# Loading, norming and counting the first weight chunk in halves, in a fused cross-attention and FFN kernel

## The chip, the cores and the metric

One Trainium2 chip, 8 cores, one program on each with its own batch element. The metric is the time of the slowest core in microseconds.

## What is computed

```python
x = x + xattn(layernorm(x), ctx, mask)       # 32 query heads, 8 KV heads of 128, RMS norm of q and k
x = x + ffn(layernorm(x))                    # w1, w2: 1376x512, w3: 512x1376
# ffn: every weight is first quantized to 16 codes and back, in blocks of 64:
absmax = max(|flat|); n = flat / where(absmax == 0, 1, absmax)
bounds = (CODE[:-1] + CODE[1:]) * 0.5
w = CODE[searchsorted(bounds, n)] * absmax
h = silu(x @ w1.T) * (x @ w2.T); out = h @ w3.T
```

Per core x is 128x512 and the context 128x512. Every core quantizes all of the FFN's weights for itself; this is most of the work.

## The kernel before, in words

**Chunks.** The FFN's weights come as 17 chunks: 0 to 10 are tiles of w1 and w2 (128 rows of each, 1024 columns), 11 to 16 are pieces of w3 (576 to 1024 columns). A chunk is loaded (L440), DVE takes the largest magnitude of each block of 64 (absmax, L840), replaces zeros (safe, L847), takes the reciprocal (rmax, L853), and DVE or ACT multiplies by it (norm, L859 or L670). Then one of two ways leads from the normed value to the code:

- *Mask lane* (chunks 0, 4, 6, 3, 5, 9, 2, 7, 14 in this order). Fifteen bounds go as one alone and seven pairs. The mask of the one is made by DVE (mask_of_one, L866). For each pair ACT applies a clipped linear map whose rounding to int16 counts how many of the two bounds lie below (count_mask, L685), and DVE turns counts into the bit pattern of an fp16 mask (mask_of_pair, L874). PE adds each mask, times a scaled identity, into a PSUM bank for each half of the chunk (add_mask, L484): one product for the mask of one, two for each pair. The two banks are then multiplied by the block's magnitude (scale_dve, L884, or scale_act, L696). Masks and counts have rings of 4 buffers each.
- *Chain lane* (chunks 1, 12, 13, 8, 10, 11, 15, 16). ACT counts the pairs likewise (count_chain, L709), and DVE turns them into terms and adds them up in 15 steps (chain, L898 to L942).

PE turns the finished chunk (turn_w12, L468; turn_w3, L590) and ACT stores it as w12T or w3T (L715, L722).

**Attention.** Slabs of 1 MB hold the projections: k0, k1, v0, v1, then q and o by groups. Three buffers in a ring take them. project_kv (L500) multiplies the context with slabs 0 to 3, in four quarters each; the first slab is loaded as four quarters of 256 KB (L448), each with its own semaphore. From the K products ACT takes squares (L733), DVE adds epsilon (add_eps_k, L947), POOL takes the inverse root (root_k, L1078), DVE applies it (norm_k, L955), PE turns the result (turn_k, L468), and ACT stores it as kT times the norm weights wqk (store_k, L743). wqk is the product of the two small norm weights, made by key_weight on DVE (L961, L963). The layer norm of x is layer_norm on DVE in three steps (L972, L975 and L977, L982), with its root on POOL (root_x), then turn_x on PE and store_x on ACT.

**Order.** Every operation has a tick in the table AT, and each engine runs its own operations in the order of their ticks; between engines there are semaphores only. Hence an instruction that waits holds up all behind it on its engine. SP issues the loads in the order of the list LOADS (L145), from L442 on, one after another; from slab 3 and from the sixth chunk of w1 and w2 on it waits for a buffer to come free. At the start ACT makes the 15 scaled identities (L660), once POOL has made the identity.

The order around the change, before: SP issues the two small norm weights, chunk 0, x, chunks 11 and 4, the context, the first quarter of slab 0, chunk 1, the second quarter, chunk 6, the third and the fourth, chunk 5, slab 1, the mask, slab 2. PE does masks 0 to 2 of chunk 0, the first quarter of K, masks 3 to 5, the second quarter, masks 6 and 7, the last two quarters, and then turns the first half of chunk 0, which ACT stores as w12T. Later ticks run on from there: the second K slab, turn_k, the V slabs, turn_x, queries.

Of the kernel before, what the change touches and what calls it, by code (L numbers as in the profile page):

```python
# [130 lines left out]
for _g in range(G):  # L131
# [11 lines left out]
NF_RING, MASK_RING, COUNT_RING, CHAIN_RING, CODE_BANKS = 5, 4, 4, 4, 3  # L143
TERM_STEP = [0, 1, 2, 4, 5, 8, 9]
LOADS = [('small', 0), ('chunk', 0), ('x', 0), ('chunk', 11), ('chunk', 4), ('ctx', 0), ('first_slab', 0), ('chunk', 1),  # L145
         ('first_slab', 1), ('chunk', 6), ('first_slab', 2), ('first_slab', 3), ('chunk', 5), ('slab', 1),
         ('mask', 0), ('slab', 2), ('slab', 3), ('chunk', 3), ('slab', 4), ('chunk', 14), ('chunk', 16),
         ('slab', 5), ('chunk', 13), ('slab', 6), ('chunk', 15), ('chunk', 12), ('slab', 7), ('chunk', 8),
         ('slab', 8), ('chunk', 2), ('chunk', 9), ('slab', 9), ('slab', 10), ('slab', 11), ('slab', 12),
         ('chunk', 10), ('chunk', 7), ('slab', 13), ('slab', 14), ('slab', 15), ('slab', 16), ('slab', 17),  # L150
         ('slab', 18), ('slab', 19)]
AT = {
    "absmax": [2, 38, 304, 119, 22, 70, 62, 436, 238, 310, 412, 9, 208, 176, 145, 204, 156],
    "add_attention": [684],
    "add_eps_k": [87, 114],
    "add_eps_q": [196, 231, 261, 366, 419, 479, 525, 603],
    "add_mask": [[14, 19, 23, 32, 35, 39, 46, 50], [63, 64, 67, 73, 80, 98, 101, 105], [124, 126, 152, 157, 160, 165, 182, 186],
        [214, 216, 223, 228, 248, 253, 260, 270], [297, 299, 301, 305, 323, 355, 357, 363], [409, 415, 417, 427,
        430, 468, 472, 474], [520, 530, 532, 536, 546, 553, 591, 595], [612, 615, 636, 638, 643, 649, 652, 658],
        [681, 685, 690, 697, 702, 706, 707, 713]],  # L160
    "chain": [[88, 93, 99, 104, 109, 112, 115, 123, 132, 137, 180, 184, 245, 251, 257], [263, 268, 271, 283, 291, 296, 298,
        331, 341, 344, 348, 353, 359, 367, 380], [384, 386, 394, 399, 402, 405, 406, 443, 449, 458, 462, 466,
        470, 489, 495], [499, 502, 504, 511, 517, 519, 523, 529, 540, 545, 548, 555, 561, 568, 574], [577, 579,
        583, 589, 593, 596, 599, 613, 621, 628, 633, 637, 646, 655, 660], [671, 674, 676, 679, 696, 700, 704,
        710, 714, 716, 719, 722, 725, 728, 732], [735, 738, 739, 744, 748, 751, 754, 758, 761, 763, 766, 770,
        776, 778, 781], [784, 785, 787, 793, 796, 797, 799, 803, 804, 806, 807, 809, 811, 813, 815]],
    "copy_oT": [265, 327, 379, 445, 497, 556, 614, 661],
    "copy_pT": [252, 312, 364, 431, 483, 544, 600, 651],
    "copy_q": [185, 215, 250, 358, 411, 471, 515, 592],
    "copy_qT": [194, 262, 321, 372, 438, 492, 554, 607],  # L170
    "copy_v": [127, 163],
    "count_chain": [[58, 61, 68, 72, 92, 96, 103], [234, 239, 242, 246, 269, 275, 278], [302, 306, 350, 354, 392, 396, 400], [456,
        460, 467, 476, 505, 509, 512], [528, 531, 547, 550, 584, 588, 601], [609, 618, 629, 632, 677, 682, 688],
        [712, 717, 733, 736, 740, 746, 749], [752, 755, 764, 767, 786, 789, 792]],
    "count_mask": [[10, 12, 15, 21, 24, 29, 34], [37, 40, 45, 51, 53, 84, 86], [100, 130, 142, 144, 148, 153, 158], [167, 171,
        175, 178, 181, 199, 203], [259, 284, 288, 308, 315, 322, 328], [332, 335, 338, 342, 368, 374, 382],
        [429, 434, 440, 446, 485, 494, 501], [539, 560, 563, 566, 569, 623, 639], [644, 648, 653, 657, 662, 665,
        673]],
    "down": [[791, 794, 800], [802, 805, 808], [810, 812, 814], [816, 822, 823]],
    "exp": [227, 294, 346, 403, 464, 522, 576, 635],  # L180
    "gate_or_up": [[[718, 721, 723, 726], [727, 731, 734, 737]], [[None, None, None, None, 741, 745, 750, 753], [None, None, None,
        None, 756, 760, 765, 768]], [[None, None, None, None, None, None, None, None, 772, 775, 777], [None,
        None, None, None, None, None, None, None, 779, 782, 783]]],
    "hidden": [742, 774, 790],
    "key_weight": [1],
    "layer_norm": [[3, 5, 13], [687, 691, 708]],
    "mask_of_one": [11, 44, 97, 172, 255, 347, 439, 552, 650],
    "mask_of_pair": [[17, 20, 25, 28, 31, 36, 42], [48, 54, 55, 66, 76, 91, 95], [108, 139, 149, 151, 155, 159, 168], [174, 190,
        197, 225, 226, 232, 235], [266, 289, 293, 316, 324, 329, 337], [362, 365, 377, 421, 426, 432, 433],
        [477, 480, 488, 526, 534, 538, 543], [559, 598, 611, 619, 620, 641, 645], [654, 659, 669, 689, 692, 698,  # L190
        703]],
    "max_scores": [219, 287, 340, 395, 461, 514, 571, 630],
    "norm_act": [None, None, None, None, None, None, None, None, [387, 422, 450, 453], None, None, [192, 207, 211, 573], None,
        None, None, [693, 701, 705, 709]],
    "norm_dve": [8, 49, 319, 141, 33, 83, 79, 451, None, 325, 428, None, 229, 191, 162, None, 170],
    "norm_k": [102, 128],
    "norm_p": [241, 307, 356, 416, 475, 535, 586, 642],
    "one_over_sum": [237, 303, 352, 410, 469, 533, 582, 640],
    "project": [[279, 282, 286, 290], [333, 336, 339, 343], [390, 393, 398, 401], [452, 454, 457, 459], [513, 516, 521, 524],
        [564, 567, 570, 572], [624, 627, 631, 634], [663, 668, 672, 678]],  # L200
    "project_kv": [[26, 41, 52, 56], [82, 85, 90, 94], [106, 113, 117, 120], [134, 140, 143, 147]],
    "queries": [[169, 173, 177, 179], [193, 195, 206, 209], [230, 236, 240, 243], [326, 345, 349, 351], [375, 381, 404, 407],
        [441, 444, 463, 465], [496, 498, 508, 510], [557, 575, 580, 585]],
    "rmax": [6, 47, 313, 135, 30, 78, 74, 448, 249, 318, 424, 18, 224, 189, 154, 222, 166],
    "root_k": [89, 116],
    "root_q": [198, 233, 264, 369, 423, 481, 527, 606],
    "root_x": [7, 694],
    "safe": [4, 43, 309, 131, 27, 75, 69, 442, 244, 314, 420, 16, 217, 183, 150, 218, 161],
    "scale_act": [None, [111, 121], None, None, None, None, None, None, [720, 724]],
# [40 lines left out]
def build(nc, x, ctxT, mask, slabs, qnw, knw, wff, out):  # L250
    es = ExitStack()
    with es:
# [99 lines left out]

        def chunk_cols(c):
            return CHUNK if c < TILES else BLK * W3_BLOCKS[c - TILES]

        def chunk_ap(c):

            if c < TILES:
# [786 lines left out]
```

## Time and profile before

| | us |
|---|---|
| median of 3 runs | 221.73 |
| lowest, highest | 221.44, 258.38 |
| the profiled execution's own time | 221.86 |
| its span (slowest core, 3) | 220.0 |
| spans of the 8 cores | 217.1 to 220.0 |

The span runs from the first to the last instruction of a core; the execution's own time also holds what lies around it. The page and the trace are of core 3 where nothing else is said. TensorE's granted clock is 1.00 of full speed on that core throughout. Engines: PE the matrix engine, PEld its weight loads, DVE the vector, ACT the scalar engine, SPq the queue from which SP issues the loads.

### The profile page before, as it was taken

The numbers are of one execution on the slowest core, as the hardware profiler recorded it, in microseconds if no ns is written. First come the engines' busy times: TensorE is split into PE (matmuls) and PEld (weight loads), VectorE is DVE, ScalarE is ACT, GpSimd is POOL, SyncE is SP. The second block draws the span as 40 slices with busy tenths as digits, with TensorE's granted clock in tenths as the row PEclk, the third lists the DMA queues.
The fourth block names the chain that finished last, engine by engine and source line by source line (L and its number), as shares of the span: only waits on it lengthen the run. The fifth ranks groups of instructions, "written<-read, shape, count | busy, mean of one in ns | idle before, by whom it ended". The sixth has DMA issues, their size and how long they took to land.

```text
span 220.0 us, 3160 instructions; the slowest of 8 cores (217.1 to 220.0 us)
## 1 busy us (share of the span) xinstructions
PE 198.4 (90%) x986; PEld 119.0 (54%) x986; DVE 200.8 (91%) x355; ACT 192.8 (88%) x437; POOL 16.7 (8%) x19
## 2 busy tenths in 40 slices
PE   0049899999999997999999999999899999999993
PEld 0014354544654653555555464545454557999993
DVE  0498889999999999999999999989999999899980
ACT  7079699999999999999999999999999999993501
POOL 1000002300201200011020201200100010000000
PEclk9999999999999999999999999999999999999999
DMA  4999994887861069183790730654000000000001
GB/s 58 258 182 296 315 311 153 304 286 254 280 248 67 0 198 305 72 265 119 219 326 27 231 155 0 168 215 191 0 3 0 1 0 3 1 3 0 0 3 48
DMA packets 7024, 30.61 MB, mean 139 GB/s; under 512 B 992, under 2 KB 1632, under 8 KB 4576
## 3 DMA queue, kind: packets, MB, share of 16 engines
q1 hardware_dynamic: 7008, 30.41, 43.3%
q8 instruction: 8, 0.13, 0.2%
q14 instruction: 8, 0.07, 0.1%
HBM read 30.15 MB, written 0.26 MB: 138 GB/s over the span
## 4 chain that ended last, share of the span: by engine, by line
ACT 42%; PE 36%; DMA 11%; issue 6%; SPq 3%; DVE 1%; ACTq 0%
ACT mask_counts L685 12%; DMA slab<-in_slabs 11%; ACT chain_counts L709 9%; PE attn_ps L562 6%; PE proj_ps L524 6%; ACT w12T L715 4%; ACT w_nat L670 4%; ACT sq_sb L733 4%; PE proj_ps L604 3%; PE attn_ps L619 3%; PE s_ps L604 3%; PE turn_ps L604 3%; PE code_ps L484 3%; ACT s_sb L778 3%; PE s_ps L543 2%
## 5 line engine op out<-in xcount | busy, mean ns | idle before, releaser
L484 PE MATMUL code_ps<-masks,ident_s 128*128 128x512 f16 x270 | 65.9, 388 | 13.9 <-DVE masks L866 13.9
L685 ACT ACTIVATE mask_counts<-w_nat 128x1024 int16<-128x1024 f32 x63 | 64.4, 1092 | 7.1 <-DVE w_nat L859 7.1
L709 ACT ACTIVATE chain_counts<-w_nat 128x1024 int16<-128x1024 f32 (+2 forms) x56 | 53.6, 1022 | 1.8 <-DVE pos L898 1.2
L484 PEld LDWEIGHTS code_ps<-masks,ident_s 128*128 128x128 f16 x270 | 26.6, 99 | 48.5 <-issue 24.3
L524 PE MATMUL proj_ps<-slab,xT 128*128 128x512 f32 x64 | 30.3, 595 | 0.5 <-DMA slab<-in_slabs 0.4
L562 PE MATMUL attn_ps<-slab,ctx_sb 128*128 128x512 f32 x64 | 29.7, 594 | 0.2 <-ACT ctx_sb L790 0.2
L874 DVE TENSOR_SCALAR masks<-mask_counts 128x1024 int16<-128x1024 int16 x63 | 26.0, 417 | 2.1 <-PE code_ps L484 1.8
L898 DVE TENSOR_SCALAR term<-chain_counts 128x1024 f32<-128x1024 int16 (+2 forms) x40 | 24.9, 644 | 0.0
L1078 POOL TENSOR_TENSOR rq<-ssq,minus_half 128x4 f32<-128x4 f32 x10 | 14.5, 1448 | 131.7 <-DVE ssq L951 105.4
L840 DVE TENSOR_REDUCE amax<-w_nat 128x16 f32<-128x1024 f32 (+2 forms) x17 | 19.8, 1170 | 4.1 <-DMA w_nat<-in_wff 4.1
L524 PEld LDWEIGHTS proj_ps<-slab,xT 128*128 128x128 f32 x64 | 11.5, 190 | 12.2 <-issue 10.6
L562 PEld LDWEIGHTS attn_ps<-slab,ctx_sb 128*128 128x128 f32 x64 | 11.3, 190 | 10.3 <-issue 10.2
L859 DVE TENSOR_TENSOR w_nat<-w_nat,rmax 128x1024 f32<-128x1024 f32 (+2 forms) x14 | 16.3, 1172 | 0.0
L715 ACT ACTIVATE w12T<-wT_ps 128x512 f32<-128x512 f32 x22 | 14.3, 652 | 2.2 <-PE wT_ps L468 2.1
L468 PEld LDWEIGHTS wT_ps<-ident,w_nat 128*128 128x128 f32 x88 | 10.6, 141 | 8.4 <-issue 4.9
L468 PE MATMUL wT_ps<-ident,w_nat 128*128 128x128 f32 x88 | 13.3, 274 | 0.5 <-DVE w_nat L884 0.5
L778 ACT ACTIVATE s_sb<-s_sb,nmax 128x128 f32<-128x128 f32 x32 | 12.8, 452 | 0.1
L670 ACT ACTIVATE w_nat<-w_nat,rmax 128x64 f32<-128x64 f32 x46 | 12.2, 371 | 0.0
L543 PEld LDWEIGHTS s_ps<-kT,qT_sb 128*128 128x128 f32 x64 | 8.4, 191 | 3.2 <-issue 2.5
L992 DVE SCALAR_TENSOR_TENSOR s_sb<-s_ps,rq,mask_sb 128x128 f32<-128x128 f32 x32 | 9.0, 347 | 1.1 <-PE s_ps L543 0.9
L733 ACT ACTIVATE sq_sb<-proj_ps 128x128 f32<-128x128 f32 x36 | 9.8, 327 | 0.0
L942 DVE TENSOR_TENSOR w_nat<-w_nat,safe 128x1024 f32<-128x1024 f32 (+2 forms) x8 | 9.1, 1138 | 0.1
(91 smaller groups left out, 322.3 us busy)
## 6 DMA issues: line engine op xcount, KB each, us to landing
slab<-in_slabs SPq DMA_DIRECT2D x19, 1024.0 KB, 7.0
w_nat<-in_wff SPq DMA_DIRECT2D x13, 512.0 KB, 7.7
w_nat<-in_wff SPq DMA_DIRECT2D x3, 480.0 KB, 8.6
slab<-in_slabs SPq DMA_DIRECT2D x4, 256.0 KB, 15.7
w_nat<-in_wff SPq DMA_DIRECT2D x1, 288.0 KB, 8.5
x_sb<-in_x SPq DMA_DIRECT2D x1, 256.0 KB, 7.1
ctx_sb<-in_ctxT SPq DMA_DIRECT2D x1, 256.0 KB, 11.1
out<-slab SPq DMA_DIRECT2D x1, 256.0 KB, 2.0
```

Of the source, the lines that this page charges most:

```text
L468: mm = pe.transpose(bank[0:cols, k * rows:(k + 1) * rows], src[k], ident[0:rows, 0:rows])
L484: mm = pe.matmul(code_bank(a, h)[:, 0:hi - lo], ident_s[:, s, :], masks[:, n % MASK_RING, lo:hi], start=(i == 0), stop=(i == MASKS - 1 and ...
L524: mm = pe.matmul(proj_ps[:, :], xT[:, k, :], w[:, k, :], start=(k == 0), stop=(k == KT - 1))
L562: mm = pe.matmul(attn_ps[:, :], oT_sb[:, j * P:(j + 1) * P], w[:, j, :], start=(g == 0 and j == 0), stop=(g == G - 1 and j == J - 1))
L604: mm = pe.matmul(ffn_ps[item % 3][:, i * P:(i + 1) * P], w12T[:, m, k, t * P:(t + 1) * P], xT[:, k, :], start=(k == 0), stop=(k == KT - 1))
L670: ins = act.activation(w[:, b * BLK:(b + 1) * BLK], w[:, b * BLK:(b + 1) * BLK], ACT.Copy, scale=rmax[:, c, b:b + 1])
L685: act.activation(mask_counts[:, n % COUNT_RING, 0:chunk_cols(c)], chunk_ap(c), ACT.Relu, bias=bias, scale=scale)\
L709: act.activation(chain_counts[:, n % CHAIN_RING, 0:chunk_cols(c)], chunk_ap(c), ACT.Relu, bias=bias, scale=scale)\
L715: act.activation(w12T[:, m, :, c * P:(c + 1) * P], heads(wT_bank(order)[:, :]), ACT.Copy).then_inc(w_stored, 1)
L840: dve.tensor_reduce(amax[:, c, 0:chunk_cols(c) // BLK], blocks(chunk_ap(c)), AX.X, ALU.max, apply_absolute_value=True).then_inc(amax_done, 1)
L874: dve.tensor_scalar(masks[:, n % MASK_RING, 0:cols].bitcast(I16), mask_counts[:, m % COUNT_RING, 0:cols], float(MASK_PAIRS[p][2]), float(M ...
L898: return dve.tensor_scalar(to, chain_counts[:, n % CHAIN_RING, 0:cols], a, b, ALU.mult, ALU.max if a < 0 else ALU.min)
```

## The change

Chunk 0 is loaded as two halves of 512 columns, with a semaphore of its own for the first. norm_half on DVE takes absmax, safe, rmax, norm and the mask of one of the first half; count_half on ACT counts its first three pairs, pair_half on DVE makes their masks, and add_half on PE adds the first four masks into the first bank. absmax, safe, rmax, norm, and the mask of one and the first three pairs of chunk 0 then work on the second half only; pairs four to seven take the whole chunk as before. In LOADS the half goes first, x and the two small loads move behind slab 1, ahead of the mask. key_weight and layer_norm of x move back in DVE's order to where norm_k of the first K slab is: after chain step 2 of chunk 1 come layer_norm steps 1 and 2, norm_k(0), chain step 3, key_weight, layer_norm step 3. On POOL root_x comes after root_k(0). On PE the first quarter of K moves from behind mask 2 to behind mask 5, the second from behind mask 5 to behind mask 6. All later orders are the same as before, on every engine (ticks are 11 higher). Further additions are without effect here: adding by DMA is built for chain steps that the empty ADD_BY_DMA lists, and the waits on `chained` in chain are named by step, with more exact counts.

```diff
+FIRST = 0
+HALF_PASSES = 3
+ADD_BY_DMA = ()
-LOADS = [('small', 0), ('chunk', 0), ('x', 0), ('chunk', 11), ('chunk', 4), ('ctx', 0), ('first_slab', 0), ('chunk', 1),
-         ('first_slab', 1), ('chunk', 6), ('first_slab', 2), ('first_slab', 3), ('chunk', 5), ('slab', 1),
-         ('mask', 0), ('slab', 2), ('slab', 3), ('chunk', 3), ('slab', 4), ('chunk', 14), ('chunk', 16),
+LOADS = [('half', 0), ('chunk', 0), ('chunk', 11), ('chunk', 4), ('ctx', 0), ('first_slab', 0), ('chunk', 1),
+         ('first_slab', 1), ('chunk', 6), ('first_slab', 2), ('first_slab', 3), ('chunk', 5), ('slab', 1), ('x',
+         0), ('small', 0), ('mask', 0), ('slab', 2), ('slab', 3), ('chunk', 3), ('slab', 4), ('chunk', 14),
...
+    "add_half": [16, 17, 18, 19],
+    "count_half": [11, 12, 13],
-    "key_weight": [1],
-    "layer_norm": [[3, 5, 13], [687, 691, 708]],
+    "key_weight": [117],
+    "layer_norm": [[108, 109, 118], [698, 702, 719]],
+    "norm_half": [1],
-    "norm_k": [102, 128],
+    "norm_k": [110, 139],
+    "pair_half": [7, 8, 9],
-    "project_kv": [[26, 41, 52, 56], [82, 85, 90, 94], [106, 113, 117, 120], [134, 140, 143, 147]],
+    "project_kv": [[45, 53, 58, 62], [88, 91, 96, 100], [115, 124, 128, 131], [145, 151, 154, 158]],
...
+        def in_halves(a, p):
+            return a == 0 and MASK_LANE[0] == FIRST and p < HALF_PASSES
+        def first_cols(a, p):
+            return D if in_halves(a, p) else 0
...
-                sp.dma_start(chunk_ap(c), wff[:, at:at + chunk_cols(c)]).then_inc(chunk_in[c], 16)
+                lo = D if c == FIRST else 0
+                sp.dma_start(chunk_ap(c)[:, lo:], wff[:, at + lo:at + chunk_cols(c)]).then_inc(chunk_in[c], 16)
+            def load_half():
+                at = FIRST * CHUNK
+                sp.dma_start(chunk_ap(FIRST)[:, 0:D], wff[:, at:at + D]).then_inc(half_in, 16)
...
+            def add_half(i):
+                pe.wait_ge(half_masked, i + 1)
+                if i == 0:
+                    pe.wait_ge(scales_done, 1)
+                for s in [0] if i == 0 else [2 * i - 1, 2 * i]:
+                    pe.matmul(code_bank(0, 0)[:, 0:D], ident_s[:, s, :], masks[:, i % MASK_RING, 0:D], start=(i == 0), stop=False)
...
                 for h, (lo, hi) in enumerate(halves(c)):
+                    if h == 0 and in_halves(a, i - 1):
+                        continue
...
+            def count_half(p):
+                act.wait_ge(half_normed, 1)
+                scale, bias = MASK_PAIRS[p][:2]
+                act.activation(mask_counts[:, p % COUNT_RING, 0:D], chunk_ap(FIRST)[:, 0:D], ACT.Relu, bias=bias, scale=scale)\
+                    .then_inc(half_counted, 1)
...
+            def norm_half():
+                w, nb = chunk_ap(FIRST)[:, 0:D], D // BLK
+                amax_h, safe_h, rmax_h = amax[:, FIRST, 0:nb], safe[:, FIRST, 0:nb], rmax[:, FIRST, 0:nb]
+                dve.wait_ge(half_in, 16)
+                dve.tensor_reduce(amax_h, blocks(w), AX.X, ALU.max, apply_absolute_value=True).then_inc(half_amax, 1)
+                dve.wait_ge(half_amax, 1)
+                dve.scalar_tensor_tensor(safe_h, amax_h, 0.0, amax_h, op0=ALU.is_equal, op1=ALU.add).then_inc(half_safe, 1)
+                dve.wait_ge(half_safe, 1)
+                dve.reciprocal(rmax_h, safe_h).then_inc(half_rmax, 1)
+                dve.wait_ge(half_rmax, 1)
+                dve.tensor_tensor(blocks(w), blocks(w), spread(rmax[:, FIRST, :], 0, D), ALU.mult).then_inc(half_normed, 1)
+                dve.wait_ge(half_normed, 1)
+                dve.tensor_scalar(masks[:, 0, 0:D], w, float(BOUND[0]), MASK_ONE[0], ALU.is_le, ALU.mult).then_inc(half_masked, 1)
+            def pair_half(p):
+                dve.wait_ge(half_counted, p + 1)
+                dve.tensor_scalar(masks[:, p + 1, 0:D].bitcast(I16), mask_counts[:, p, 0:D],
+                                  float(MASK_PAIRS[p][2]), float(MASK_PAIRS[p][3]), ALU.mult, ALU.min).then_inc(half_masked, 1)
```

## Rows read from the trace of the kernel before

**Rows 1.** The page: head, and busy us (share of the span) of each engine.

```profile
span 220.0 us, 3160 instructions; the slowest of 8 cores (217.1 to 220.0 us)
...
PE 198.4 (90%) x986; PEld 119.0 (54%) x986; DVE 200.8 (91%) x355; ACT 192.8 (88%) x437; POOL 16.7 (8%) x19
```

**Rows 2.** Busy by stretch: length, PE, PEld, DVE, ACT, POOL, PEclk, DMA share, GB/s.

```profile
28.00:183.00 155.00, 151.72 (x648) 80.50 (x646) 152.90 (x279) 154.45 (x364) 15.36 (x11) 1.00 0.46 155
30.00:40.00 10.00, 10.00 (x39) 4.81 (x37) 10.00 (x18) 9.89 (x33) 2.25 (x2) 1.00 0.69 245
```

**Rows 3.** Timeline of ACT: start, us, instruction, idle time before it and releaser.

```profile
12.20 11.47 ACT L685 ACTIVATE mask_counts<-w_nat 128x1024 int16<-128x1024 f32 x12 [7.05 <-DVE w_nat L859]
...
27.60 0.60 ACT L715 ACTIVATE w12T<-wT_ps 128x512 f32<-128x512 f32 x1 [1.93 <-PE wT_ps L468]
```

**Rows 4.** Timeline of PEld: weight loads for the last quarters of K.

```profile
25.14 0.30 PEld L500 LDWEIGHTS proj_ps<-slab,ctx_sb 128*128 128x128 f32 x2 [1.09 <-DMA slab<-in_slabs]
25.76 0.19 PEld L500 LDWEIGHTS proj_ps<-slab,ctx_sb 128*128 128x128 f32 x1 [0.32 <-DMA slab<-in_slabs]
```

**Rows 5.** Timeline of ACT on cores 0 and 5, and their spans from all cores' list.

```profile
11.25 11.47 ACT L685 ACTIVATE mask_counts<-w_nat 128x1024 int16<-128x1024 f32 x12 [6.10 <-DVE w_nat L859]
...
25.54 0.60 ACT L715 ACTIVATE w12T<-wT_ps 128x512 f32<-128x512 f32 x1 [0.93 <-PE wT_ps L468]
...
10.12 9.58 ACT L685 ACTIVATE mask_counts<-w_nat 128x1024 int16<-128x1024 f32 x10 [4.98 <-DVE w_nat L859]
...
25.70 0.60 ACT L715 ACTIVATE w12T<-wT_ps 128x512 f32<-128x512 f32 x1 [1.41 <-PE wT_ps L468]
...
core 0: 217.3 us, clock 1.000
...
core 5: 217.4 us, clock 1.000
```

**Rows 6.** Timeline of DVE, from the start to 14 us.

```profile
4.07 0.16 DVE L961 TENSOR_TENSOR wqk<-qn_sb,kn_sb 128x1 f32<-128x1 f32 x1 [4.07 <-DMA kn_sb<-in_knw]
...
8.52 1.22 DVE L840 TENSOR_REDUCE amax<-w_nat 128x16 f32<-128x1024 f32 x1 [4.10 <-DMA w_nat<-in_wff]
9.66 0.68 DVE L972 BATCH_NORM_STATS2 stats<-x_sb 128x6 f32<-128x512 f32 x1
...
10.94 1.23 DVE L859 TENSOR_TENSOR w_nat<-w_nat,rmax 128x1024 f32<-128x1024 f32 x1
...
13.75 0.54 DVE L982 TENSOR_SCALAR s_sb<-x_sb,mv,rstd 128x512 f32<-128x512 f32 x1
```

**Rows 7.** Timeline of SP's queue: issues of loads.

```profile
0.74 0.36 SPq L454 DMA_DIRECT2D qn_sb<-in_qnw  x1
...
1.62 0.42 SPq L440 DMA_DIRECT2D w_nat<-in_wff  x1
...
14.17 1.96 SPq L457 DMA_DIRECT2D mask_sb<-in_mask  x1
```

**Rows 8.** The page's list of loads: count, KB each, us from issue to landing.

```profile
x_sb<-in_x SPq DMA_DIRECT2D x1, 256.0 KB, 7.1
...
mask_sb<-in_mask SPq DMA_DIRECT2D x1, 64.0 KB, 17.0
```

**Rows 9.** Busy by stretch, columns as in rows 2: DMA in two microseconds.

```profile
3.00:4.00 1.00, 0.00 (x0) 0.00 (x0) 0.00 (x0) 1.00 (x6) 0.00 (x0) 1.00 0.79 70
...
10.00:11.00 1.00, 0.00 (x0) 0.00 (x0) 0.93 (x6) 0.00 (x0) 0.10 (x1) 1.00 0.94 320
```

**Rows 10.** Timeline: norm_k(0), then norm_k(1), turn_k(1) and store_k(1).

```profile
35.73 0.68 DVE L955 TENSOR_TENSOR q_sb<-proj_ps,rq 128x512 f32<-128x512 f32 x1
...
42.47 0.68 DVE L955 TENSOR_TENSOR q_sb<-s_ps,rq 128x512 f32<-128x512 f32 x1
...
43.79 0.60 PE L468 MATMUL turn_ps<-ident,q_sb 128*128 128x128 f32 x4
...
44.65 0.73 ACT L743 ACTIVATE kT<-turn_ps,wqk 128x512 f32<-128x512 f32 x1
```

## What the change will do to the time

> **What bounds the kernel now.** I read the page's first lines, then the busy time by stretch, then the start of each engine. Of a span of 220.0 us PE, DVE and ACT are each busy about nine tenths [rows 1], so no single one is "the" bound. From 28 to 183 us ACT is busy 154.45 of 155 us, DVE 152.90 and PE 151.72 [rows 2]: here the reader is to see three full queues, each in an order written out by hand. Nothing in this stretch can be made up, and what arrives late at its start is late at the end. The last 37 us are mostly PE's, in the same order before and after the change. The time that can be won lies ahead of 28 us.
>
> There ACT has two gaps. It waits 7.05 us for the first normed chunk and begins to count at 12.20 us; later it waits 1.93 us for a turned tile of w12T and goes on at 27.60 us [rows 3]. The second gap decides, not the first. PE can turn that tile only when it is through the first K projection, which stands ahead of it in its queue, and that waits for its last two quarters of the slab: weights are loaded at 25.14 and 25.76 us, each time with "DMA slab" as the releaser [rows 4]. Two other cores bear it out: core 5 starts to count at 10.12 us, core 0 at 11.25 us, and yet they reach that store at 25.70 and 25.54 us, and their spans are 217.4 and 217.3 us [rows 5]. A start 1.13 us earlier was worth nothing. On core 3 the span ends 192.4 us after the store, on cores 0 and 5 191.8 and 191.7 us after it. So I forecast the shift of the store at 27.60 us, and then ask what the moved work does behind it.
>
> **The change, part by part.**
>
> *The start of the counting.* Today chunk 0 lands at 8.52 us; absmax (1.22 us), two short instructions and the norm (1.23 us) follow, with bn_stats (0.68 us) in between, and ACT starts 3.68 us after the landing [rows 6, 3]. For a half 3.68 less 0.68 for bn_stats and less some 0.5 for each of the two long ones leaves 2.0 us. The landing of the half is not shown. Low end: the 0.5 KB load of kn_sb is in by 4.07 us, from an issue 0.42 us after the one at 0.74 us, so 2.9 us, and no half lands sooner than that after its issue at 0.74 us: 3.6 us. High end: the 6.9 us that lie between chunk 0's issue at 1.62 and its landing: 7.6 us [rows 6, 7]. I take 5.3 us; ACT then starts near 7.3 us instead of 12.20. Added are about 0.3 us on ACT (three more instructions) and 0.9 us on DVE (eight more), all inside the gaps of this stage. The second half lands near 7.3 us and is normed by 9 us; the seven counts of chunk 0 (twelve such take 11.47 us today [rows 3]) are then through some 4.5 us earlier. The next chunk, 4, is normed behind two absmax passes of DVE, which costs one of these: without any transfer in the way the store would come about 3.5 us earlier.
>
> *The transfers up to the last quarter slab.* They move it as follows. (1) The first issue for weights goes out at 0.74 instead of 1.62 us: 0.88 us [rows 7]. (2) The two small loads are 128 four-byte elements each. From 3 to 4 us, as they land, the DMA engines are 0.79 busy at 70 GB/s, where later they carry 320 GB/s at 0.94 [rows 9]: the 70 KB would need 0.21 us at that rate, and 0.58 us is left. The saving is 0.9 us at most, if the microsecond before is as bad, and 0 at least, if the engines were only starting up; I take 0.5. (3) x, 256 KB, is no longer ahead. Low end: it landed 7.1 us after its issue [rows 8], which follows chunk 0's of 0.42 us at 1.62 [rows 7], so at about 9.2 us, 0.7 us behind chunk 0. High end: about 4.0 MB are queued up to the last quarter, which lands 23.8 us after 2 us, so 256 KB cost 1.5 us. I take 1.2. (4) Chunk 0 goes as two transfers of 2 KB rows for one of 4 KB rows. Low end 0, if only bytes count; high end 1.5 us, if a half is as dear as an average quarter slab of the same bytes and shape on top of what the whole costs. The quarter slabs are the nearest rows, and the last of them came only 0.6 us behind the one before [rows 4], so I take 0.3. Together 0.88 + 0.5 + 1.2 - 0.3 = 2.3 us, with ends at 0.1 and 3.3. As 2.3 is less than 3.5, the transfers stay the limit: the store comes at 25.3 us. In PE's queue the first two quarters of the K projection move behind two or three more mask passes; that hides their landing, and nothing reads their sum before the last quarter is in. A stall that goes from ACT's start is thus found again just ahead of the store: some 3 us instead of 1.9.
>
> The 128 rows of a half are 2 KB long. The Trainium skill (DMA: Bandwidth & Descriptors, Specifications) gives 512 bytes as the size from which an engine runs at line rate; by that rule term (4) is 0 and the shift would be 2.6 us. The trace leans that way with its 0.6 us between two quarters [rows 4], but that is one pair.
>
> *The work that moves behind the merge.* key_weight (two instructions) and the first layer norm (bn_stats, two small ones, the subtraction) run today while DVE and ACT wait for chunks. Behind the change they stand in DVE's queue around norm_k of the first K slab, where norm_k(0) is at 35.73 us today [rows 10]. They are 0.68 + 0.54 us [rows 6] and four short ones near 0.16 us: 1.86 us. DVE has no gap there: 10.00 of 10 us busy from 30 to 40 us [rows 2]. What is queued behind them: chain steps, add_eps_k(1), an absmax and norm_k(1). Who waits for that: PE's turn_k(1) and, behind it, ACT's store_k(1). norm_k(1) ends at 43.15 us, the turn starts at 43.79 and ends at 44.39, and ACT takes it at 44.65 [rows 10]. The slack is about 0.5 us on PE (0.64 less a handover) and 0.26 us on ACT, so of 1.86 us some 1.1 us come through to ACT, which never stands idle in this stretch and can't make it up. DVE itself is 1.86 us late; its own idle time of 2.1 us up to 183 us (155 less 152.90) can absorb the difference bit by bit, but not all of it in time. I put the loss at 1.3 us, with ends at 0 (if the pieces find slack that the rows don't show) and 1.9 us (if all of it comes through). The layer norm wants x near 33.5 us and key_weight the small loads a little later. The mask, which is issued right behind them and behind the same bytes as today, lands 17.0 us after its issue at 14.17, at 31.2 us [rows 7, 8], and all before it is in by then; so no wait comes from there. SP reaches x and the small ones behind eleven other issues, where it was held back by the transfers already; the three issues of 0.4 us delay the mask and slabs 2 and 3 by nothing that PE sees, since these are wanted after the norm of the first K slab. POOL's root_x moves behind root_k(0), between the second and the third step of the layer norm; norm_k(0), a chain step and key_weight lie there on DVE and hide it.
>
> **Sum.** The profiled execution took 221.86 us, 1.86 us more than its span; the median of the runs is 221.73. 221.86 - 2.3 + 1.3 = 220.86, and less the 0.13 us between it and the median 220.7 us. A measurement of this kernel can tell about 2%, 4.4 us, from no change; this is far inside it.
>
> **Rivals.**
> (A) *The earlier start comes through.* The transfers land early enough (shift 3.3 to 3.5 us) and the moved DVE work finds slack, so that little or nothing is given back. For it: DVE's idle time of 2.1 us exceeds the 1.86 us moved. Against it: rows 5, and the slack of 0.26 us at store_k(1). A shift of 3.4 less 0.4 gives 218.7 us. Halfway, 2.3 us with nothing given back, it is 219.4 us.
> (B) *The moved DVE work decides: slower.* Place: norm_k(1), turn_k(1) and store_k(1). Price: the full 1.86 us on all three engines. It decides as soon as the store at 27.60 us comes less than 1.9 us earlier, which it does if the halves' 2 KB rows cost over 1 us of DMA time or the small loads and x saved only their low ends. With a shift of 0.9 us the time is 221.73 + 1.0 = 222.7 us. For it: DVE is full there. Against it: two of the three terms of the shift are issue time and bytes taken from ahead.
> (C) *The first half brings nothing.* It shares the engines with the second half and lands with it near 7.3 us; counting starts at 9.3 us. ACT's 13.5 us of counting up to 25.67 us then shift by 2.9 us, still more than 2.3, and the time stays that of the forecast. The change would not do what it says, and the clock would not show it.
>
> **How the numbers follow.** My forecast, a gain of 0.4 to 1.8 us with the transfers as limit and the loss in DVE's queue, gets 0.42, (C) counted in it. (A) gets 0.35, of which 0.2 for about 219.4 and 0.15 for about 218.7 and below. (B) gets 0.2; 0.03 is left for anything else. The range from 218.4 to 222.8 us leaves out some 0.2. The forecast's own range is 220.0 to 221.4 us. Faster by over 2% (below 217.3 us) would need the whole early shift and more: 0.05. Slower by over 2%: 0.02. Within 2%: 0.93.
>
> **What would show it.** ACT's first count near 7 us, counts of 512 columns; an idle gap of ACT of about 3 us just ahead of the first w12T store, that store at about 25.3 us, and "DMA slab" still the releaser of L500's last quarters near 23.4 us. Then bn_stats at 33 to 35 us and a gap of 1 to 1.4 us on PE ahead of the second turn_ps, and on ACT ahead of the second kT. The distance from the w12T store to the end of the span grows from 192.4 to about 193.7 us. I am wrong if the store moves by more than 3 us or less than 1.5, if that distance does not grow, or if x or the small loads appear as a releaser.

## The result and the profile after

The changed kernel takes 221.12 us in the median beside 222.41 us of the kernel before on the same chips; the ratio is 0.9953 with a 95% interval of 0.9933 to 0.9972. By the ratio that is 1.0 us faster, far inside the 2% line, and the interval leaves out 1. In some executions two or four cores show a granted clock of 0.82 to 0.92 and the time is over 20 us longer; the medians count these, the ratios leave them out, and slab_first below, whose profile fell in one, is read on its six other cores. The profiled execution took 221.12 us, its span is 219.3 us, and its slowest core is core 1.

Head and busy line of the page after, to be held against [rows 1]:

```profile
span 219.3 us, 3235 instructions; the slowest of 8 cores (216.0 to 219.3 us)
...
PE 199.7 (91%) x986; PEld 118.7 (54%) x986; DVE 201.3 (92%) x363; ACT 193.7 (88%) x440; POOL 16.6 (8%) x19
```

DVE has eight more instructions and 0.5 us more of work, ACT three and 0.9 us more (core 1 held against core 3). The early part of ACT's timeline on core 1, against [rows 3] and core 1's own 11.63 and 26.25 us of before:

```profile
5.43 1.67 ACT L741 ACTIVATE mask_counts<-w_nat 128x512 int16<-128x512 f32 x3 [0.30 <-DVE w_nat L913]
7.65 5.70 ACT L734 ACTIVATE mask_counts<-w_nat 128x512 int16<-128x512 f32 x7 [0.55 <-DVE w_nat L940]
14.12 2.95 ACT L734 ACTIVATE mask_counts<-w_nat 128x1024 int16<-128x1024 f32 x3 [0.78 <-DVE w_nat L940]
...
18.69 2.18 ACT L734 ACTIVATE mask_counts<-w_nat 128x1024 int16<-128x1024 f32 x2 [1.62 <-DVE masks L957]
...
25.09 0.60 ACT L771 ACTIVATE w12T<-wT_ps 128x512 f32<-128x512 f32 x1 [2.14 <-PE wT_ps L504]
```

ACT begins to count 6.2 us earlier and reaches the w12T store 1.2 us earlier. The stretch between is 5.0 us longer. Of that 4.1 us are idle time, which grows from 1.2 to 5.4 us (most of it in the brackets), and 0.9 us are ACT's own work. The cause of the idle time stands in DVE's and PEld's timelines of the same core; the last two rows answer to [rows 4]:

```profile
3.54 0.69 DVE L907 TENSOR_REDUCE amax<-w_nat 128x8 f32<-128x512 f32 x1 [3.54 <-DMA w_nat<-in_wff]
...
17.10 1.22 DVE L899 TENSOR_REDUCE amax<-w_nat 128x16 f32<-128x1024 f32 x1 [2.68 <-DMA w_nat<-in_wff]
```

```profile
22.63 0.30 PEld L546 LDWEIGHTS proj_ps<-slab,ctx_sb 128*128 128x128 f32 x2 [2.24 <-DMA slab<-in_slabs]
23.27 0.52 PEld L546 LDWEIGHTS proj_ps<-slab,ctx_sb 128*128 128x128 f32 x2 [0.34 <-DMA slab<-in_slabs]
```

The waits for DMA have grown: 2.24 us ahead of the third quarter, where core 3 had 1.09 in [rows 4], and a new one of 2.68 us for chunk 1. The comparison with core 3 flatters, as not every core of the kernel before waits there. On its core 1 PE stood still for the second quarter and not for the third and fourth:

```profile
21.20 1.12 PE L500 MATMUL proj_ps<-slab,ctx_sb 128*128 128x512 f32 x2 [0.78 <-DMA slab<-in_slabs]
...
23.89 1.88 PE L500 MATMUL proj_ps<-slab,ctx_sb 128*128 128x512 f32 x4
```

In the kernel before PE itself waits for the third quarter on cores 3 and 5 only (0.60 and 0.23 us), for the second on 1, 2 and 7 (0.54 to 0.78 us), for the first on 0 and 6. In the changed kernel it waits for the second on all eight cores (0.28 to 1.79 us) and for the third on seven (0.16 to 1.74 us). Behind the store, PE and ACT of core 1, against [rows 10]:

```profile
42.44 0.66 PE L504 MATMUL turn_ps<-ident,q_sb 128*128 128x128 f32 x4 [1.00 <-DVE q_sb L1046]
```

```profile
43.13 0.69 ACT L799 ACTIVATE kT<-turn_ps,wqk 128x512 f32<-128x512 f32 x1 [0.87 <-PE turn_ps L504]
```

Two waits that the kernel before does not have: PE for norm_k(1), ACT for PE.

As the cores differ by up to 3 us, the readings below are taken on all eight: ACT's first count, ACT's first w12T store, the second kT behind that store, and the end of the span behind it (mean, and the lowest of the cores, which is free of slab waits later on). All are us.

| kernel | first count | store | kT 2 behind it | end behind it, mean / lowest | ratio to before (95%) |
|---|---|---|---|---|---|
| before | 11.2 | 26.26 | 17.05 | 192.2 / 191.70 | 1 |
| changed | 5.7 | 24.11 | 18.04 | 193.5 / 192.80 | 0.9953 (0.9933 to 0.9972) |
| after_again | 5.8 | 23.77 | 18.03 | 193.2 / 192.69 | 0.9932 (0.9906 to 0.9959) |
| whole_chunk | 8.2 | 23.25 | 18.10 | 193.2 / 192.77 | 0.9939 (0.9920 to 0.9959) |
| halves_alone | 7.3 | 26.26 | 17.05 | 192.0 / 191.71 | 1.0020 (0.9993 to 1.0047) |
| loads_back | 7.1 | 26.32 | 18.03 | 193.3 / 192.67 | 1.0054 (1.0025 to 1.0084) |
| small_late | 9.0 | 25.05 | 17.05 | 192.4 / 191.77 | 0.9961 (0.9938 to 0.9984) |
| small_slab | 9.1 | 24.64 | 17.05 | 192.3 / 191.75 | 0.9938 (0.9913 to 0.9962) |
| slab_first (six cores) | 5.6 | 22.95 | 18.11 | 193.6 / 192.81 | 0.9938 (0.9908 to 0.9969) |
| slab_first_whole | 8.4 | 23.23 | 18.11 | 193.0 / 192.86 | 0.9869 (0.9844 to 0.9893) |
| ln_late_before | 10.2 | 26.31 | 18.11 | 193.4 / 192.78 | 1.0050 (1.0021 to 1.0079) |
| ln_later | 5.7 | 23.40 | 17.05 | 193.4 / 192.90 | 0.9953 (0.9938 to 0.9968) |
| pool_work | 5.6 | 24.50 | 17.72 | 192.7 / 192.34 | 0.9909 (0.9876 to 0.9942) |
| ln_gap | 5.8 | 22.92 | 18.4 to 23.3 | 195.0 / 193.37 | 1.0022 (0.9997 to 1.0046) |

The first two columns are means over the cores; the kT column is the commonest value, and the whole spread for ln_gap, where no two cores agree. after_again is the changed kernel once more. Each row is one profiled execution; the store's mean moved by 0.3 us between two executions of the changed kernel, so smaller differences in it say nothing. The ratios are each to the kernel before on the same chip, and a chip was shared by four kernels.

### The profile page after: what moved, and what is told of

It is laid out like the page before. It is cut to its first block, busy times and chain, and to the rows that moved or that the text cites. A ratio compares the mean times of both kernels' runs of the same rounds, so it can differ in the third digit from the quotient of the medians.

```text
span 219.3 us, 3235 instructions; the slowest of 8 cores (216.0 to 219.3 us)
## 1 busy us (share of the span) xinstructions
PE 199.7 (91%) x986; PEld 118.7 (54%) x986; DVE 201.3 (92%) x363; ACT 193.7 (88%) x440; POOL 16.6 (8%) x19
## 4 chain that ended last, share of the span: by engine, by line
PE 51%; ACT 19%; DMA 14%; DVE 6%; issue 6%; SPq 3%; ACTq 0%; DVEq 0%
DMA slab<-in_slabs 14%; PE proj_ps L570 10%; PE attn_ps L608 8%; PE code_ps L530 7%; ACT mask_counts L734 5%; ACT chain_counts L765 4%; PE proj_ps L650 3%; PE attn_ps L665 3%; PE turn_ps L650 3%; PE s_ps L650 3%; ACT w_nat L718 3%; PE s_ps L589 2%; PE wT_ps L504 2%; ACT w12T L771 2%; PE turn_ps L504 2%
## 5 line engine op out<-in xcount | busy, mean ns | idle before, releaser
L734 ACT ACTIVATE mask_counts<-w_nat 128x1024 int16<-128x1024 f32 (+1 forms) x63 | 63.1, 1057 | 3.1 <-DVE masks L957 1.6
L530 PE MATMUL code_ps<-masks,ident_s 128*128 128x512 f16 x263 | 63.3, 383 | 0.0
L530 PEld LDWEIGHTS code_ps<-masks,ident_s 128*128 128x128 f16 x263 | 26.0, 99 | 33.6 <-issue 9.7
L957 DVE TENSOR_SCALAR masks<-mask_counts 128x1024 int16<-128x1024 int16 (+1 forms) x63 | 25.1, 406 | 1.8 <-PE code_ps L530 1.7
L1173 POOL TENSOR_TENSOR rq<-ssq,minus_half 128x4 f32<-128x4 f32 x10 | 14.4, 1441 | 138.0 <-DVE ssq L1042 105.5
L899 DVE TENSOR_REDUCE amax<-w_nat 128x16 f32<-128x1024 f32 (+3 forms) x17 | 19.3, 1140 | 2.8 <-DMA w_nat<-in_wff 2.7
L608 PEld LDWEIGHTS attn_ps<-slab,ctx_sb 128*128 128x128 f32 x64 | 11.3, 190 | 10.3 <-issue 10.2
L940 DVE TENSOR_TENSOR w_nat<-w_nat,rmax 128x1024 f32<-128x1024 f32 (+3 forms) x14 | 15.8, 1131 | 0.0
L546 PE MATMUL proj_ps<-slab,ctx_sb 128*128 128x512 f32 x16 | 8.0, 612 | 3.4 <-DMA slab<-in_slabs 3.4
L513 PE MATMUL code_ps<-masks,ident_s 128*128 128x512 f16 x7 | 3.3, 623 | 7.7 <-DVE masks L915 6.0
```

What stands on the lines that cost most here:

```text
L530: mm = pe.matmul(code_bank(a, h)[:, 0:hi - lo], ident_s[:, s, :], masks[:, n % MASK_RING, lo:hi], start=(i == 0), stop=(i == MASKS - 1 and ...
L608: mm = pe.matmul(attn_ps[:, :], oT_sb[:, j * P:(j + 1) * P], w[:, j, :], start=(g == 0 and j == 0), stop=(g == G - 1 and j == J - 1))
L734: act.activation(mask_counts[:, n % COUNT_RING, lo:chunk_cols(c)], chunk_ap(c)[:, lo:], ACT.Relu, bias=bias, scale=scale)\
L899: dve.tensor_reduce(amax[:, c, lo // BLK:chunk_cols(c) // BLK], blocks(chunk_ap(c)[:, lo:]), AX.X, ALU.max, apply_absolute_value=True).the ...
L957: dve.tensor_scalar(masks[:, n % MASK_RING, lo:cols].bitcast(I16), mask_counts[:, m % COUNT_RING, lo:cols], float(MASK_PAIRS[p][2]), float ...
```

## The experiments

**Is it the halves?** Two kernels, one that takes the halves out of the changed kernel and one that puts them alone into the kernel before.

```diff
# whole_chunk, against the changed kernel (and no add_half, count_half, norm_half, pair_half)
-FIRST = 0
+FIRST = -1
-LOADS = [('half', 0), ('chunk', 0), ...
+LOADS = [('chunk', 0), ...
# halves_alone, against the changed kernel: early places as before for all else
+LOADS = [('small', 0), ('half', 0), ('chunk', 0), ('x', 0), ('chunk', 11), ...
+    "layer_norm": [[12, 14, 27], ...   "root_x": [16, ...   "key_weight": [0]
```

> The changed kernel with chunk 0 in one piece again (load, norm, counts); the order of the loads and the late layer norm stay. Theory (the last quarter of the first slab sets the first w12T store, a mean of 24.1 us over the cores in the changed kernel and 26.3 before; ACT's start is hidden): ACT starts to count some 2 us later, near 8 us, but the store stays at 24.1 us give or take 0.3, the stretch from there to the end stays 193.5 us, and the time is that of the changed kernel, ratio to before 0.993 to 0.997. Rival (the halves bring the gain): the store goes back by over 1 us, ratio 1.000 or more.

> The kernel before with chunk 0 in halves as in the change, and with the change's order of the first K quarters on PE; small loads, x, key_weight and the layer norm are early as before. Theory (the halves are hidden behind the slab): ACT counts from about 7 us instead of 10 to 12, but the store stays near 26.3 us give or take 0.4, the stretch behind it 191.7 us on undisturbed cores, ratio to before 0.998 to 1.002. Rival (the halves cost DMA time): store 0.5 us later or more, ratio 1.002 to 1.005.

The halves bring nothing. Without them ACT starts 2.5 us later and the store is no later; the ratio 0.9939 lies with those of the changed kernel. The store was even earlier than I expected, 23.25 us for 24.1 give or take 0.3. Alone, the halves start ACT four microseconds earlier than before and leave the store at 26.26 us, where it was; that the two means agree to the hundredth is chance, as the cores of halves_alone lie between 24.89 and 27.58 us. Its ratio, 1.0020, is on the line between theory and rival, and the unmoved store speaks for the theory. ACT of core 4 in halves_alone shows where the lead goes:

```profile
6.97 1.67 ACT L741 ACTIVATE mask_counts<-w_nat 128x512 int16<-128x512 f32 x3 [1.83 <-DVE w_nat L913]
...
25.73 0.60 ACT L771 ACTIVATE w12T<-wT_ps 128x512 f32<-128x512 f32 x1 [1.80 <-PE wT_ps L504]
```

Before, that core began at 11.85 us and stored at 26.30.

**Is it the order of the loads?**

```diff
# loads_back, against the changed kernel
-LOADS = [('half', 0), ('chunk', 0), ('chunk', 11), ... ('slab', 1), ('x', 0), ('small', 0), ('mask', 0),
+LOADS = [('small', 0), ('half', 0), ('chunk', 0), ('x', 0), ('chunk', 11), ... ('slab', 1), ('mask', 0),
# small_late, against the kernel before
-LOADS = [('small', 0), ('chunk', 0), ('x', 0), ... ('slab', 1), ('mask', 0),
+LOADS = [('chunk', 0), ('x', 0), ... ('slab', 1), ('small', 0), ('mask', 0),
-    "key_weight": [1],
+    "key_weight": [105],
```

> The changed kernel with the two small loads ahead of the half and x behind chunk 0 again, as before the change; halves and late layer norm stay. Theory (issue time and bytes ahead of the last quarter slab are what moved the store): the store goes back by 1.9 us (0.88 issue, 0.5 small loads, 0.5 to 1.5 x), to about 26.0 us, the stretch behind it stays 193.5 us, ratio to before 1.003 to 1.008: slower than before. Rival (the halves bring the gain): still 0.995 to 1.000.

> The kernel before with only the two small loads moved behind slab 1, and key_weight behind norm_k(0) on DVE (0.35 us instead of the 1.86 us of moved work); x and the layer norm stay early, chunk 0 whole. Theory: the store comes 0.9 (issue) to 1.4 us (issue and small packets) earlier, near 25.0 us, and DVE's 0.35 us fit into the 0.5 us of slack, so the second kT stays 17.05 us and the end 191.7 us behind the store; ratio to before 0.993 to 0.996, as much as the whole change. Rival (x ahead is what held the slab): store only 0.9 us earlier or less, 0.996 to 0.998.

Yes. With the loads put back the store returns to 26.32 us and the kernel is slower than before, since it keeps the late layer norm. The difference to the changed kernel is 2.2 us (2.5 to after_again). small_late splits it: the two small loads account for 1.2 us, 0.88 of which is issue time. This one move gains by its ratio, 0.9961, nearly what the whole change does. x was never moved alone. By difference it accounts for the other 1.0 to 1.3 us, if the halves cost nothing; between the two kernels with chunk 0 in one piece, small_late and whole_chunk, it is 1.8 us, and the halves then cost 0.5 to 0.9. And with key_weight's 0.35 us alone the second kT stays at 17.05 us: the slack of about half a microsecond is real. PEld of core 3 in loads_back, third quarter:

```profile
24.46 0.30 PEld L546 LDWEIGHTS proj_ps<-slab,ctx_sb 128*128 128x128 f32 x2 [2.34 <-DMA slab<-in_slabs]
```

**What does the late layer norm cost?** First alone, in the kernel before.

```diff
# ln_late_before, against the kernel before
-    "layer_norm": [[3, 5, 13], ...   "root_x": [7, ...   "key_weight": [1],
+    "layer_norm": [[100, 101, 106], ...   "root_x": [105, ...   "key_weight": [105],
```

> The kernel before with key_weight and the first layer norm moved back in DVE's order as in the change, and nothing else: loads and chunk 0 as before. Theory: the store stays at 26.3 us give or take 0.4, the second kT comes 1.0 us later behind it (18.05 instead of 17.05 us), the stretch to the end on undisturbed cores is 192.8 instead of 191.7 us, ratio to before 1.003 to 1.006: slower. Rival (DVE's early relief moves the start of counting by 0.5 us and with it the end): ratio 0.998 to 1.000.

It costs 1.1 us: the second kT comes 1.06 us later, the end 1.08 us later on the cores without slab waits, and the kernel is slower, 1.0050. The waits in PE's and ACT's timelines of core 6 are those of the changed kernel:

```profile
43.30 0.66 PE L468 MATMUL turn_ps<-ident,q_sb 128*128 128x128 f32 x4 [1.07 <-DVE q_sb L955]
```

```profile
43.99 0.69 ACT L743 ACTIVATE kT<-turn_ps,wqk 128x512 f32<-128x512 f32 x1 [0.91 <-PE turn_ps L468]
```

**Is it the place, or DVE's total work?** The slack at store_k(1) was my reason. If that is all, the layer norm behind norm_k(1) is cheaper.

```diff
# ln_later, against the changed kernel
-    "layer_norm": [[108, 109, 118], ...   "root_x": [114, ...
+    "layer_norm": [[140, 141, 147], ...   "root_x": [145, ...
# pool_work, against the changed kernel: key_weight and layer_norm's last step on POOL
+                    pool.tensor_scalar(xn[:, :], x_sb[:, :], mv[:, 0:1], rstd[:, 0:1], ALU.subtract, ALU.mult).then_inc(ln_x, 1)
```

> The changed kernel with the three steps of the first layer norm behind norm_k(1) in DVE's order instead of around norm_k(0), and its root behind root_k(1) on POOL; key_weight stays. Theory (the 1.2 us by which the stretch behind the store has grown are the layer norm ahead of norm_k(1)): the waits of PE's second turn_ps (1.0 us) and of ACT's second kT (0.86 us) go, the stretch from the store to the end is 192.4 to 193.0 us instead of 193.5, ratio to before 0.990 to 0.993. Rival (DVE is full, its total work decides wherever it stands): the waits move to another place and the stretch stays 193.5 us, ratio 0.995.

> The changed kernel with key_weight and the layer norm's last step (the subtraction and scaling of 128x512) on POOL instead of DVE, 0.85 us of DVE's 1.86 us of moved work. Theory (what DVE gets extra in its full stretch comes out at the end, wherever it stands): on cores without slab waits the stretch from the store to the end falls from 192.8 to between 191.8 and 192.1 us, the wait of ACT's second kT from 0.86 to about 0.1 us; ratio to before 0.990 to 0.993. Rival (the growth is not DVE's work but its place or the loads behind it): 192.6 or more.

ln_later speaks against the half of my reason that names the place. The two waits are gone, kT 2 is back at 17.05 us, and the end is 192.90 us behind the store at best: nothing is won. The list of waits of core 5 from 28 to 190 us has the new ones:

```profile
PE code_ps L530 <- DVE masks L957: 0.8, 1, 0.8
ACT mask_counts L734 <- DVE masks L957: 0.7, 1, 0.7
```

The test isn't clean, though. The root of the layer norm now comes late on POOL, and DVE stands idle for it, on every core for 0.3 to 0.4 us; here core 5:

```profile
41.02 0.55 DVE L1073 TENSOR_SCALAR s_sb<-x_sb,mv,rstd 128x512 f32<-128x512 f32 x1 [0.35 <-POOL rstd L1173]
```

Up to that much of the loss may be this wait and not DVE's work. The greater part, some 0.8 us of 1.2, can't be, and stands at another place than store_k(1): DVE is nearly full, and what it is given extra comes out at one place or the next. Only one other place was tried. pool_work takes 0.85 us off DVE and 0.46 comes back at the end (192.34 for 192.80), with kT 2 at 17.72. That is outside both expectations, between them. A loss of the size that is missing is in the timelines of core 4, POOL and then DVE:

```profile
34.55 3.69 POOL L1182 TENSOR_SCALAR s_sb<-x_sb,mv,rstd 128x512 f32<-128x512 f32 x1
```

```profile
35.76 1.70 DVE L986 TENSOR_SCALAR term<-chain_counts 128x1024 f32<-128x1024 int16 x2
```

The same pair of term instructions takes 1.29 us in the changed kernel. While POOL works on the subtraction, seven times as long as DVE needs for it [rows 6], DVE loses 0.4 us. It is so on all eight cores. No run took POOL's work and these two apart, so that POOL is the cause is argued from the coincidence.

**Can the work stand in the gap ahead of the merge?**

```diff
# ln_gap, against the changed kernel
-... ('first_slab', 3), ('chunk', 5), ('slab', 1), ('x', 0), ('small', 0), ('mask', 0),
+... ('first_slab', 3), ('x', 0), ('small', 0), ('chunk', 5), ('slab', 1), ('mask', 0),
-    "layer_norm": [[108, 109, 118], ...   "root_x": [114, ...   "key_weight": [117],
+    "layer_norm": [[69, 70, 73], ...   "root_x": [72, ...   "key_weight": [71],
```

> The changed kernel with x and the small loads right behind the last quarter of the first slab, and layer norm steps 1 and 2 and key_weight in DVE's gap between absmax of chunk 6 and the fourth pair of chunk 4, step 3 behind that pair; the root ahead of root_k(0) on POOL. Theory (moved work is free where DVE waits for the slab anyway): the store stays at 24.1 us, the waits of turn_ps and kT go, the stretch behind the store is 192.2 to 192.8 us, ratio to before 0.989 to 0.992. Rival (chunk 5 and slab 1 then land too late, behind 256 KB and the small ones): a wait for chunk 5 on DVE or for slab 1 on PE of up to 1.5 us takes the gain, ratio 0.994 to 0.998.

The rival held, and by more than I gave it. The store comes at 22.92 us, but slab 1 is late. PE of core 7:

```profile
31.05 5.40 PE L546 MATMUL s_ps<-slab,ctx_sb 128*128 128x512 f32 x8 [3.26 <-DMA slab<-in_slabs]
```

On that core DVE also waits 1.51 us for kn_sb and 1.12 us for chunk 5. 256 KB put ahead of the next thing needed undo what a gap in DVE's queue gives.

**If the slab is the limit, load it sooner.**

```diff
# slab_first, against the changed kernel; slab_first_whole the same on whole_chunk; small_slab the same on small_late
-... ('first_slab', 1), ('chunk', 6), ('first_slab', 2), ('first_slab', 3), ('chunk', 5), ...
+... ('first_slab', 1), ('first_slab', 2), ('first_slab', 3), ('chunk', 6), ('chunk', 5), ...
```

> The changed kernel with chunk 6 loaded behind the third and fourth quarter of the first slab instead of ahead of them: 512 KB less ahead of what PE waits for. Theory (the last quarter slab sets the store): the store comes 1 to 2 us earlier than in the changed kernel, mean near 22.3 to 23 us, until the counting itself limits it; absmax of chunk 6 waits for its chunk, and the stretch behind the store grows by 0 to 0.8 us over 193.3; ratio to before 0.988 to 0.993. Rival (the slab isn't the limit): no shift, ratio 0.994 to 0.996.

> slab_first with chunk 0 in one piece again. If the halves are worth something once the slab comes early, this is slower than slab_first: store later by 0.5 us or more, as ACT starts to count 2.5 us later and its counts up to the store take 13.5 us from 8.2 us (21.7 us plus turn: 22.3 us at the earliest). Theory: a difference of 0 to 0.7 us in favour of the halves, ratio 0.990 to 0.994. Rival (halves only cost): equal to or faster than slab_first.

> small_late with chunk 6 also loaded behind the third and fourth quarter of the first slab. Theory: the slab comes another 1 to 1.5 us earlier, ACT's start near 11 us now limits (its counting takes 13.5 us and ends at 24.5 us or so): store 24.2 to 24.8 us, end 191.7 to 192.2 us behind it, ratio to before 0.988 to 0.993. Rival (absmax of chunk 6 now holds DVE at the merge): end 192.5 us or more behind the store, ratio 0.994 or more.

slab_first_whole is the fastest kernel of the study, 0.9869, 2.9 us below the kernel before. It was not run on one chip with the changed kernel, but its interval lies wholly under both of that one's. What the sooner slab gave it is not shown: its store comes at 23.23 us in the mean, whole_chunk's at 23.25, and those two ran on different chips, whose medians of the kernel before are 222.33 and 221.43 us. On one chip small_slab, 0.9938, against small_late, 0.9961, is a gain of 0.4 us at the store with intervals that overlap. The rival of slab_first_whole, that halves only cost, held: with them the ratio is 0.9938, outside the 0.988 to 0.993 that I expected of slab_first, though its store came at 22.95 us as expected. On three cores of slab_first_whole the store no longer waits at all. Core 4, ACT:

```profile
7.49 9.57 ACT L734 ACTIVATE mask_counts<-w_nat 128x1024 int16<-128x1024 f32 x10 [2.36 <-DVE w_nat L940]
...
21.96 0.60 ACT L771 ACTIVATE w12T<-wT_ps 128x512 f32<-128x512 f32 x1
```

Here the start of the counting decides after all. On six of the eight cores of slab_first_whole PE waits for no quarter of the slab, and the store follows ACT's first count by 14.4 to 14.9 us: the cores that start at 7.4 to 7.6 us store at 21.8 to 22.5, those that start at 8.8 and 9.7 us at 23.7 and 24.4. In whole_chunk PE waits for no quarter on four cores. In the kernel before the distance is 14.3 to 15.6 us with its waits for the slab, so there the counting and the slab ended close together, and an earlier start alone could win little. With the halves the slab holds again: in slab_first PE waits for the second quarter on all six cores (0.59 to 2.60 us) and never for the last two. Chunk 1 stands ahead of that quarter, and no run moved it; whether the halves would pay then is open. It also bears on my reading of whole_chunk: where PE waits for no quarter, a sooner slab can't move the store.

Why the halves lose 0.7% here, with stores as early, stays open: the end behind the store is over 194 us on three of the six cores and 192.8 to 193.1 on the others, which is the spread of the next section, and no run took that apart. small_slab's store, 24.64 us, is where I expected it but only 0.4 us before small_late's, and its ratio of 0.9938 just misses the 0.988 to 0.993. The 191.75 us behind the store confirm that absmax of chunk 6 does not hold DVE.

**The changed kernel again.**

> The changed kernel once more, on the chip of these three: ratio to before 0.995 give or take 0.002, store near 24.1 us, 192.8 us from there to the end on undisturbed cores.

The store comes at 23.77 us, 0.3 us before the first time, and the end as expected; the ratio of 0.9932 is at the rim of what I wrote and its interval overlaps the first.

## Why the prediction was right, and where it was not

The forecast was 1.0 us faster than before, made of a shift of the w12T store by 2.3 us and a loss of 1.3 us behind it. Measured over eight cores the store moved by 2.15 us (26.26 to 24.11) and the stretch behind it grew by 1.25 us in the mean, 1.10 on the cores without slab waits. The whole moved by 1.0 us. The mechanism was the forecast one, but the close agreement owes something to errors that offset each other. Step by step:

- *What bounds the kernel*: right in that the first slab's transfers hold the store once the counting starts early, shown by halves_alone (start four microseconds earlier, store unmoved) and by loads_back (halves kept, store back at 26.32 us). Too narrow in two ways. I read "the last two quarters" off core 3, and PE waits for the third on only one other core of the kernel before. And that the start was worth nothing, read off cores 0 and 5, held only as long as the slab ended as late as the counting; in slab_first_whole the store follows the start.
- *The start of the counting*: the mechanism right, the size off. I took 5.3 us for the landing of the half and 3.6 us as the earliest; the eight cores had it at 3.54 to 4.27 us, core 1 first, 2.8 us after its issue and just under my low end. ACT started at 5.4 to 6.2 us and not at 7.3. The low end was set by a load of 0.5 KB, as if a half could not land sooner than the small one behind other issues. Nothing hangs on it in this change, since the start is hidden.
- *Terms (1) to (3)*, 0.88 + 0.5 + 1.2 = 2.6 us: measured 2.2 to 2.5 by loads_back, of which 1.2 for the small loads with their issue (I had 1.4) and 1.0 to 1.3 for x, or 1.8 for x between the kernels with chunk 0 in one piece.
- *Term (4)*, the price of two 2 KB rows for one of 4 KB: I took 0.3 us. whole_chunk's store is 0.5 to 0.9 us earlier than the changed kernel's, halves_alone's is where it was before. The Trainium skill's line rate from 512 bytes (DMA: Bandwidth & Descriptors, Specifications) asks for 0, and these two differ too much from each other to decide. If x was worth 1.8 us and the halves cost 0.5 to 0.9, both terms were too small, and their errors offset each other in the sum.
- *The waits ahead of the store*: I wrote that the move of the first two quarters behind more mask passes hides their landing; PE waits for the second on all eight cores, up to 1.79 us. The stall of ACT that I put just ahead of the store at some 3 us is at most 2.23 us there, and part of it stands before, on core 1 as 1.62 us behind the late chunk 1.
- *The work moved behind the merge*: the loss was sized right, and the two waits stood where I put them, 1.00 and 0.87 us for the forecast 1 to 1.4. ln_late_before shows it alone, 1.1 us. But the reason was half of it. I argued from the slack at one place; ln_later took the work past that place and most of the loss stayed, the rest being uncertain by the wait for POOL's root. DVE has 2.1 us of idle time in 155 on core 3 [rows 2] and 1.3 us on core 6, which waits for no slab. Of the 1.86 us moved 0.8 us cost nothing; of key_weight's 0.35 us alone, in small_late, all but 0.07.
- *Rivals*: (A) fell with the loss. (B) fell because the shift, 2.15 us, exceeded the loss; its mechanism is real none the less, and loads_back, where the shift is gone, is that case: slower, 1.0054. (C) did not occur: on core 1 the first half was in at 3.54 us and the second about a microsecond later. Its point was right that the time would not show it.

## What to carry to other kernels

Follow the first wait of the full stretch back to what ends it last; a faster start of another engine ahead of it is worth nothing as long as that wait stands. Look at every core, since two limits that end close together take turns, and once one is gone the other counts. A load order is read the same way: what is ahead of the transfer that is waited for counts, issues of tiny loads included. Moving two of 0.5 KB was the cheapest gain here (small_late); 512 KB that may come later added at most a little (small_slab). Work taken out of an idle stretch and put into a full one is paid for beyond a small slack, here 1.1 us for 1.86 and next to nothing for 0.35. Moving it inside the full stretch, to one later place, did not help here.

## What the runs showed of the hardware

- POOL's subtraction and scaling of 128x512 took 3.69 us, DVE's 0.54 us, and during it two DVE instructions of one input took 1.70 us for 1.29, on all eight cores, while those of two inputs kept their 1.21 to 1.22 us. The Trainium skill (GPSIMD Engine Reference, Specifications) says that POOL shares its SBUF interfaces with VectorE, in contention with VectorE's instructions of a two-port mode or of two SBUF inputs. A loss is seen here, 0.41 us on two instructions of one input; those of two inputs lost nothing, against the second half of that rule as far as VectorE's side goes. Whether POOL lost time to them isn't shown, as no run has its instruction without them.
- Two loads of 128 four-byte elements, 0.5 KB each, ahead of all others delayed the store that waits for the first slab by 1.2 us; 0.88 us of that is their two issues on SP.
- With nothing ahead, 256 KB landed 2.8 to 3.5 us after the issue at 0.74 us, by core.
- Cores of one execution differ in 1 MB slab loads. In the kernel before the median from issue to landing is 6.0 us on core 6 and 7.8 us on core 1, and the stretch behind the store is 191.7 and 193.5 us. On core 1 of both kernels PE waits for a slab twice between 60 and 150 us, 0.9 and 1.1 us in all, on core 6 never. In that execution the four slowest cores are the four with the slowest slab loads (medians of 6.9 to 7.8 us against 6.0 to 6.6). The page's list of loads on these two cores:

```profile
slab<-in_slabs SPq DMA_DIRECT2D x19, 1024.0 KB, 7.8
```

```profile
slab<-in_slabs SPq DMA_DIRECT2D x19, 1024.0 KB, 6.0
```

What makes a core one or the other was not looked into.
